# Gram blocks and inverses of a chunked delta rule: transposed on VectorE instead of by PE's identity matmuls

**Profiler page.** How to read it: one execution, slowest core, us unless ns; L and a number is a source line. 1 busy time by engine, 2 the same in 40 slices (tenths; PEclk the granted TensorE clock), 3 DMA queues, 4 the chain that set the end, 5 groups by cost and what they waited for, 6 DMA issues and landing times. The chain is left out here.

```text
span 4776.3 us, 135635 instructions
## 1 busy us (share of the span) xinstructions
PE 4273.0 (89%) x50498; PEld 3248.0 (68%) x50498; DVE 2877.3 (60%) x5179; ACT 2280.3 (48%) x4908; POOL 1883.9 (39%) x3632
## 2 busy tenths in 40 slices
PE   6999999999999999999999999849899899996666
PEld 4666666666666666666666666638788888886555
DVE  3566666666666666666666666546567567664555
ACT  2455555555555555555555555423333333332333
POOL 3355555555555555555555555422122122110000
PEclk7899999999999999999999999955555555556666
DMA  6546465555646464655556464142232232211221
GB/s 91 63 69 84 68 83 69 82 71 79 81 68 86 66 85 68 82 69 82 70 80 79 70 85 62 40 110 51 60 70 55 60 73 52 67 36 54 70 65 57
DMA packets 724089, 336.24 MB, mean 70 GB/s; under 512 B 570332, under 2 KB 663604, under 8 KB 723404
## 3 DMA queue, kind: packets, MB, share of 16 engines
q1 hardware_dynamic: 723788, 331.75, 44.2%
HBM read 197.34 MB, written 134.25 MB: 69 GB/s over the span
## 5 line engine op out<-in xcount | busy, mean ns | idle before, releaser
L1144 DVE TENSOR_TENSOR hs<-gl,P 128x544 f32<-128x544 f32 x512 | 368.2, 719 | 530.7 <-PE P L655 530.7
L1113 DVE TENSOR_REDUCE nmx<-P 91x3 f32<-91x816 f32 x512 | 512.5, 1001 | 213.0 <-PE P L530 205.6
L566 PE MATMUL P<-x,w_s 128*128 128x272 f32 x2048 | 584.2, 408 | 0.0
L573 PE MATMUL P<-hs,w_s 128*128 128x272 f32 x2048 | 579.9, 407 | 0.0
L911 ACT ACTIVATE gl<-P,vec_s 128x272 f32<-128x272 f32 x1024 | 436.7, 482 | 252.1 <-PE P L566 249.3
L1554 POOL TENSOR_TENSOR gram<-gram,mask_s 128x512 f32<-128x512 f32 x136 | 184.9, 1360 | 825.6 <-ACT gram L1479 825.6
L930 ACT ACTIVATE pT<-P 91x816 f32<-91x816 f32 x512 | 433.3, 846 | 81.0 <-PE P L545 50.6
L680 POOL TENSOR_TENSOR nparts<-nmx,ones_s 91x3 bf16<-91x3 f32 x512 | 102.2, 200 | 911.3 <-DVE nmx L1113 833.2
L566 PEld LDWEIGHTS P<-x,w_s 128*128 128x128 f32 x2048 | 359.3, 190 | 109.2 <-issue 28.0
L573 PEld LDWEIGHTS P<-hs,w_s 128*128 128x128 f32 x2048 | 350.2, 190 | 55.8 <-issue 14.3
L1613 DVE TENSOR_TENSOR inv<-inv,tmp 128x62 f32<-128x62 f32 (+15 forms) x527 | 344.1, 653 | 19.9 <-DVE tmp L1611 1.9
(11 more groups left out here) (201 smaller groups left out, 8592.2 us busy)
## 6 DMA issues: line engine op xcount, KB each, us to landing
kin<-feat_d SPq DMA_DIRECT2D x68, 768.0 KB, 8.8
feat_d<-feat SPq DMA_DIRECT2D x128, 318.5 KB
xb<-in_x SPq DMA_DIRECT2D x64, 429.0 KB, 8.1
qk_d<-parts SPq DMA_DIRECT2D x512, 51.0 KB, 7.0
feat_d<-feat SPq DMA_DIRECT2D x64, 315.0 KB
qs<-qk_d SPq DMA_DIRECT2D x64, 204.0 KB, 4.5
ks<-qk_d SPq DMA_DIRECT2D x64, 204.0 KB, 4.7
rd<-read_d SPq DMA_DIRECT2D x192, 45.5 KB
```

The source lines that it names most:

```text
L566: last = mm(P[:, 2 * (e % 2) + k, 0:L], w1_s[:, e, k * D:(k + 1) * D], x2[:, p, :], start=True, stop=True)
L573: last = mm(P[:, 7, 0:L], w2_s[:, e, k, :], hs[:, e, k, :], start=False, stop=(e == E1 - 1 and k == 1))
L1113: V.tensor_reduce(nmx[:, h % 2, :], P[0:RT, 0:2, 0:3 * HALF].rearrange("p a (t c) -> p t a c", t=3), AX.XY, ALU.max, negate=True).then_inc ...
L1144: V.tensor_tensor(hs[:, e, :, :], gl[:, e % 2, :, :], P[:, 4 + e % 2, 0:L].unsqueeze(1).to_broadcast([128, 2, L]), ALU.mult)\
```

**Old kernel.**

| what | value |
|---|---|
| time, median of 3 runs | 4772.27 us (4768.89 to 4775.56) |
| time of the profiled execution, its span | 4778.1 us, 4776.3 us |
| PE busy over the span | 89% |
| VectorE (DVE) busy over the span | 60% |
| 3700 to 4300 us, inside the memory stage: PE, DVE, ScalarE, GpSimd busy | 550.45, 385.81, 208.45, 114.62 of 600 us |
| the same stretch: granted TensorE clock | 0.55 of full |
| first and last inverse update of the solve | 3183.9 and 4324.7 us |

**Task.**

```python
q = dpfp((x @ Wq).reshape(S, B, HEADS, DK))          # S = 64 steps, B = 272 positions, 8 heads, 32 features
k = dpfp((x @ Wk).reshape(S, B, HEADS, DK))
v = (x @ Wv).reshape(S, B, HEADS, DK)
beta = sigmoid((x @ Wg).reshape(S, B, HEADS, 1))
def step(W, qkvb):
    qi, ki, vi, bi = qkvb
    v_exist = einsum('bhvk,bhk->bhv', W, ki)
    W = W + einsum('bhv,bhk->bhvk', bi * (vi - v_exist), ki)
    return W, einsum('bhvk,bhk->bhv', W, qi)
_, outs = scan(step, W0, (q, k, v, beta))
```

**Change tried.** VectorE now turns the blocks itself with its 32x32 block transpose, SBUF to SBUF: `lower` in four transposes of 32 partitions x 2048 elements (input read at a stride of 128 elements), `turn_inverse` in one of 128 x 2048 (output written at a stride of 32 elements). PE's `inverse` and `lower` (128 and 128 small matmuls a sub-block) and the copies out of PSUM by ScalarE and VectorE are gone. `unit` no longer clears `inv` and sets its diagonal: it fills `inv` with the product of `low` and a constant mask (`below`, minus one under the diagonal), which is the solve's step for s = 0, so the solve starts at s = 1 and its pairs of operations are 30 instead of 31, over s instead of s + 1 columns. The sign that the copies out of PSUM gave is now in the mask and in `subtract`.

```diff
-    SOLVE_STEPS = 2 * (SUB - 1)
+    SOLVE_STEPS = 2 * (SUB - 2)
+            sp.dma_start(below_s[:, :, :], below).then_inc(consts2_in, 16)
@@ PE
-            def lower(n, b):
...
-            def inverse(n):
...
             def first(n, r, b, c):
                 if c == 0:
                     pe.wait_ge(v_loaded[b], (r + 1) * 32)
-                    pe.wait_ge(invT_even, (n + 1) * 2)
-                    pe.wait_ge(invT_odd, (n + 1) * 2)
-                    if inside(n + 1):
-                        pe.wait_ge(low_even, (n + 2) * 2)
-                        pe.wait_ge(low_odd, (n + 2) * 2)
+                    pe.wait_ge(invT_ready, n + 1)
+                if known(n, 1):
+                    pe.wait_ge(o_ready, (n - 1) * QUADS + c + 1)
...
-                inverse(n)
-                if inside(n + 1):
-                    lower(n + 1, (f + 1) % RING)
@@ ScalarE
-                take_inverse(n)
-                if inside(n + 1):
-                    take_low(n + 1)
@@ VectorE
+            def lower(n, b):
+                dve.wait_ge(gram_out, (n + 1) * PAIRS)
+                for q in range(4):
+                    f, col = slice(SUB * q, SUB * (q + 1)), SUB * (q % 2)
+                    V.transpose(low[f, :, :, :].rearrange("p t c s -> p c t s"),
+                                gram[f, b, :, :, :, col:col + SUB].rearrange("p (c a) g h t -> p c t (a g h)", c=QUADS))\
+                     .then_inc(low_ready, 1)
             def unit(n):
...
-                units.link(V.memset(flat, 0.0))
-                units.link(V.memset(flat[:, 0::2 * SUB + 1], 1.0))
+                dve.wait_ge(low_ready, (n + 1) * 4)
+                V.tensor_tensor(inv[:, :, :, :], low[:, :, :, :],
+                                below_s[:, :, :].unsqueeze(2).to_broadcast([128, SUB, 2, SUB]), ALU.mult)\
+                 .then_inc(inv_set, 1)
+                flat = inv[:, :, :, :].rearrange("p t c s -> p (t c s)")
+                dve.wait_ge(inv_set, n * 3 + 1)
+                V.memset(flat[:, 0::2 * SUB + 1], 1.0).then_inc(inv_set, 1)
                 V.memset(flat[:, SUB::2 * SUB + 1], 1.0).then_inc(inv_set, 1)
             def solve(n):
...
-                for s in range(SUB - 1):
-                    shape = [128, SUB - 1 - s, 2, s + 1]
+                for s in range(1, SUB - 1):
+                    shape = [128, SUB - 1 - s, 2, s]
...
+            def turn_inverse(n):
+                if known(n, 1):
+                    dve.wait_ge(u2_mm, n * QUADS)
+                V.transpose(invT[:, :, :].rearrange("p (c q) t -> p c t q", c=QUADS),
+                            inv[:, :, :, :].rearrange("p t c s -> p c t s")).then_inc(invT_ready, 1)
             def period(n, r, f):
+                unit(n)
                 solve(n)
-                take_inverse(n)
+                turn_inverse(n)
                 if inside(n + 1):
-                    unit(n + 1)
-                    take_low(n + 1)
+                    lower(n + 1, (f + 1) % RING)
```

More of the change, by code:

```diff
@@ L1174, in _, with memory @@
             schedule(Round())
-def memory(nc, feat_d, ident, read_mask, read_d):
+def memory(nc, feat_d, ident, read_mask, below, read_d):
     f32 = mybir.dt.float32
@@ L1182, in memory @@
     QUADS = PAIRS // 4
-    NT = SUB // 2
-    SOLVE_STEPS = 2 * (SUB - 1)
+    SOLVE_STEPS = 2 * (SUB - 2)
     ctx = ExitStack()
@@ L1202, in memory @@
         inv = sb("inv", [128, SUB, 2, SUB])
+        below_s = sb("below_s", [128, SUB, SUB])
         tmp = sb("tmp", [128, SUB * SUB // 2])
@@ L1220, in memory @@
         gram_masked = sem("gram_masked")
[L1221 to L1224, removed]
         inv_set = sem("inv_set")
+        low_ready = sem("low_ready")
+        invT_ready = sem("invT_ready")
         solve_step = sem("solve_step")
-        inv_tr = sem("inv_tr")
-        invT_even = sem("invT_even")
-        invT_odd = sem("invT_odd")
         u1_mm = sem("u1_mm")
@@ L1309, in turn @@
                     pe.wait_ge(kqt_ready, n * PAIRS + p)
-                if p == 0 and known(n, 1):
-                    pe.wait_ge(low_even, n * 2)
-                    pe.wait_ge(low_odd, n * 2)
                 if p % 4 == 0:
@@ L1447, in period @@
                             turn(n + 1, s + 1)
-                inverse(n)
-                if inside(n + 1):
-                    lower(n + 1, (f + 1) % RING)
-            pe.wait_ge(consts2_in, 32)
+            pe.wait_ge(consts2_in, 48)
             pe.wait_ge(psum_set, 2)
@@ L1458, in _ @@
                     turn(0, s + 1)
-            lower(0, 0)
             periods(pe, period)
@@ L1480, in take_gram @@
                     .then_inc(gram_out, 1)
[L1482 to L1492, removed]
             def take_u1(n, r, f, c):
@@ L1541, in _ @@
                 take_gram(0, 0, s)
-            take_low(0)
             periods(act, period)
@@ L1568, in period @@
                         mask(n + 1, (f + 1) % RING, s)
-            pool.wait_ge(consts2_in, 32)
+            pool.wait_ge(consts2_in, 48)
             for s in range(PAIRS):
@@ L1581, in _ @@
             chain = Chain(dve, solve_step, SOLVE_STEPS)
-            units = Chain(dve, inv_step, 2)
-            def unit(n):
[L1586 to L1589, removed]
-                units.link(V.memset(flat, 0.0))
-                units.link(V.memset(flat[:, 0::2 * SUB + 1], 1.0))
-                units.end()
-                V.memset(flat[:, SUB::2 * SUB + 1], 1.0).then_inc(inv_set, 1)
@@ L1602, in solve @@
             def solve(n):
                 chain.start(n)
-                dve.wait_ge(inv_set, n + 1)
-                dve.wait_ge(low_even, (n + 1) * 2)
-                dve.wait_ge(low_odd, (n + 1) * 2)
-                for s in range(SUB - 1):
-                    shape = [128, SUB - 1 - s, 2, s + 1]
[L1609 to L1613, removed]
@@ L1614, in solve @@
-                chain.end()
[L1616 to L1620, removed]
+                dve.wait_ge(inv_set, (n + 1) * 3)
+                for s in range(1, SUB - 1):
+                    shape = [128, SUB - 1 - s, 2, s]
+                    under = slice(s + 1, SUB)
+                    step = tmp[:, 0:(SUB - 1 - s) * 2 * s].rearrange("p (t c s) -> p t c s", c=2, s=s)
+                    chain.link(V.tensor_tensor(step, low[:, under, :, s:s + 1].to_broadcast(shape),
+                                               inv[:, s:s + 1, :, 0:s].to_broadcast(shape), ALU.mult))
+                    chain.link(V.tensor_tensor(inv[:, under, :, 0:s], inv[:, under, :, 0:s], step, ALU.subtract))
@@ L1629, in _ @@
             V.memset(P[:, :, :], 0.0).then_inc(psum_set, 1)
             V.memset(u2[:, :, :, :, :], 0.0).then_inc(psum_set, 1)
-            dve.wait_ge(consts2_in, 32)
-            unit(0)
-            take_low(0)
+            dve.wait_ge(consts2_in, 48)
+            lower(0, 0)
             periods(dve, period)
@@ L1899, in early_fusion @@
 def early_fusion(nc, x, txt, tok_w, pos, vecs, wqkv, wo, wr, br, w1, w2, b2, wp, wo1, wg, bg, we, be,
-                 ident, tri, expert_rows, read_mask, expert_numbers, out):
+                 ident, tri, expert_rows, read_mask, below, expert_numbers, out):
     f32 = mybir.dt.float32
@@ L1905, in early_fusion @@
     images(nc, x, txt, tok_w, pos, vecs, wqkv, wo, wr, br, w1, w2, b2, wp, ident, tri, expert_rows, h2_d, feat_d)
-    memory(nc, feat_d, ident, read_mask, read_d)
+    memory(nc, feat_d, ident, read_mask, below, read_d)
     experts_out(nc, read_d, h2_d, vecs, wo1, wg, bg, we, be, ident, expert_numbers, out)
@@ L1948 @@
         ("read_mask", np.tile(np.triu(np.ones((B, B), np.float32)), (2, 1))),
+        ("below", np.broadcast_to(-np.tri(SUB, k=-1, dtype=np.float32), (128, SUB, SUB))),
         ("expert_numbers", np.arange(E2, dtype=np.float32).reshape(1, E2)),
```

**After the run.** Run time went down by 2.5%.

The kernel takes 4650.31 us (median of four runs, 4649.7 to 4651.35), against 4770.58 us before (also four runs): a ratio of 0.9747, 95% interval 0.973 to 0.9763. The profiled execution took 4649.7 us, its span is 4647.8 us.

What follows compares the result with a forecast made beforehand. VectorE was to bound the memory stage at 58.5 us a cycle (solve 39.4, Gram transposes 11.1, unit 3, inverse 4.1, some contention). Against 69.5 us this saves 11 us, over 16 cycles 176 us: 4595 us, range 4520 to 4710.

Steps and rivals of the forecast that it cites:

- PE loses 16.7 us a sub-block, and the time falls: Memory stage, end of each sub-block: identity matmuls and waits for VectorE's copies, 16.7 us, leave PE.
- VectorE becomes the bound, and PE waits a few us at `first`: Memory stage: VectorE does transposes, unit, solve and transpose in series, 58.5 us a cycle; PE waits a few us.
- PE's floor is about 52.8 us: Memory stage: PE's interleaved stages, 3733.33 to 3786.11 us, are what remains of its cycle, about 52.8 us.
- The solve takes 39.4 us after its shortening: VectorE's solve: 39.9 us busy, some 2 us more with gaps, about 2.5 us less for shorter steps: 39.4 us.
- Four Gram transposes of 2.8 us each, 11.1 us: VectorE, before unit: four transposes on 32 partitions each, costing as much as four full passes, 11.1 us.
- The inverse's transpose 4.1 us, `unit` 3 us: VectorE, around the solve: unit 3 us, turning the inverse 4.1 us at the price of a strided output.
- 0.9 us of contention: VectorE's cycle in the memory stage: some contention raises the sum from about 57.6 to 58.5 us.
- The cycle before is 69.5 us, and 16 cycles gain alike: Memory stage: one cycle, 3716.64 to 3786.11 us, is 69.5 us; 11 us saved in each of 16, 176 us.
- Slower, if transposes with strided reads cost 6.5 us each: VectorE's five transposes: 32.5 us together, cycle 75 us, time near 4860 us; chance of a slower kernel 0.09.
- About 4530 us, if they are as fast as dense passes: VectorE's transposes: at the speed of dense passes, PE's floor is near and the time about 4530 us.

**Why the prediction was right, and where it missed.**

The forecast was 4595 us in a range of 4520 to 4710; measured were 4650.31 us. The direction and the mechanism came out as said, the gain was 120 us instead of 176.

- *PE loses 16.7 us a sub-block, and the time falls.* Right. The mean cycle of the memory stage fell from 68.65 to 60.59 us, and 16 cycles of 8.06 us are the 129 us by which the two profiled spans differ (128.5 us; 120.3 us between the medians). This is the main cause of the measured outcome: the identity matmuls, and the waits for the copies of their results, stood in series with PE's other work and are gone.
- *VectorE becomes the bound, and PE waits a few us at `first`, its step that needs the turned inverse.* Right. In the trace VectorE is busy 959 of 1000 us without waiting for another engine, and PE goes on 0.3 to 0.5 us after the transpose of the inverse in every sub-block; it waits some 7 us a cycle there. Two runs show it from both sides: without the four Gram transposes (14.7 us less for VectorE) the mean cycle fell to 54.4 us and the time to 4545.01 us; with the longer solve put back (2.5 us more for VectorE) the mean cycle rose to 63.09 us and the time to 4698.85 us.
- *PE's floor is about 52.8 us.* Too low: 56.3 us in the middle of the stage, as the run without the Gram transposes shows. The one cycle read for it had a single gap of 1.58 us between PE's instructions; the run has gaps of up to 8.1 us, the longest once in three sub-blocks. The forecast didn't suffer from it, because VectorE's cycle stayed above this floor.
- *The solve takes 39.4 us after its shortening.* Right: 37.6 us busy and 2.1 us of gaps, 39.7 us.
- *Four Gram transposes of 2.8 us each, 11.1 us.* This is the step that failed. They take 3.66 us each, 14.7 us together, 3.6 us a cycle more than forecast. The forecast priced them as a plain pass of 2048 elements, from a 512-element pass with contiguous output at 0.69 us, and kept the price of strided access (1.03 us for 512) for the inverse alone, whose output is strided. But the Gram transposes read at a stride, and here a strided input cost as much (3.66 us) as a strided output (3.64 us). With contiguous rows on both sides all five transposes took 2.30 to 2.31 us, the mean cycle 55.4 us, and the kernel 4566.08 us.
- *The inverse's transpose 4.1 us, `unit` 3 us.* A little high: 3.64 us, and 2.6 us with the gaps. With 0.9 us of contention allowed and not needed, these gave back part of the miss by luck: VectorE's mean cycle is 60.59 us and not 58.5, 2.1 us more, 33 us over 16 cycles.
- *The cycle before is 69.5 us, and 16 cycles gain alike.* The cycle was read well, fifteen took 69.8 us each. But the last one, with no next sub-block to prepare, took 51.5 us before and 53.7 us after and gained nothing. The mean of all 16 is 68.65 us, which takes another 14 us from the gain. The remaining 8 us of the 55 between 4595 and 4650.31 us are no fault of a term: the profiled execution of the kernel before was that much slower than its median.
- *Slower, if transposes with strided reads cost 6.5 us each.* This rival named the right side of the access and put it at nearly twice its size; no run shows 6.5 us.
- *About 4530 us, if they are as fast as dense passes.* That doesn't follow from the forecast's own sum: with 2.8 us for all five, VectorE's cycle is still some 56.4 us, and the time some 4560 us. The run with contiguous rows took 4566.08 us.

The Trainium skill bears on the failed step in two places. The Trainium skill, "Vector Engine (DVE) Microarchitecture Reference", section 3.8, says of the transpose that it is "Pipelined to sustain one element per cycle per lane". The trace agrees where rows are contiguous: 2.30 us for 2048 elements, the pace of the element-wise product of that length, 2.29 us. With one strided side it doesn't: 3.64 to 3.66 us. The Trainium skill, "SBUF — State Buffer", section "Door 1: The DMA port swizzle", speaks of 16-byte lines in this memory and of a penalty for each access that moves to another line. The runs agree with the direction: at strides of 128 and of 512 bytes the same transposes took 1.58 to 1.59 times as long as with contiguous rows. That this penalty is the mechanism is not shown.

So of the 13.6 us between the cycle before (69.9 us in the middle twelve cycles) and the floor of PE's chain (56.3 us), the change gained 8.8 us and stands at 61.1 us. The missing 4.8 us are VectorE's work beyond PE's. Contiguous rows alone, in a run that otherwise kept the work, brought the cycle to 56.2 us, the floor. And of the gain of 8.06 us in the mean cycle the shorter solve made 2.5 us: with it undone and the transposes kept the kernel took 4698.85 us.

**What to carry to other kernels.**

Work that is moved from the engine that bounds to one that stands idle must be priced as a chain: the receiver's whole cycle, not its idle share, decides, and here it passed the giver's by 4.8 us (61.1 against 56.3 us). Before pricing an instruction from a row of the trace, match its access on both sides, input and output, to that row's; a stride on either one counted here. And a transpose on 32 partitions took as much time as one on 128 (2.30 and 2.31 us with contiguous rows), so four quarter passes are four passes.

**What the runs showed of the hardware.**

- VectorE's 32x32 block transpose of 2048 fp32 elements per partition takes 2.30 us with contiguous rows, 3.66 us when it reads at a stride of 512 bytes, and 3.64 us when it writes at a stride of 128 bytes.
- It takes that time on 32 partitions as on 128 (2.30 and 2.31 us with contiguous rows), and four in a row on four different groups of 32 partitions did not overlap: 14.74 us for four.
- Each time GpSimd runs an instruction during the solve shown here, a VectorE operation beside it takes 0.94 to 1.09 us more. The kernel after, GpSimd first, then VectorE:

```profile
3758.88 1.48 POOL L1493 TENSOR_TENSOR gram<-gram,mask_s 128x512 f32<-128x512 f32 x1 [9.01 <-ACT gram L1434]
```

```profile
3759.28 1.61 DVE L1549 TENSOR_TENSOR tmp<-low,inv 128x480 f32<-128x480 f32 x1
3760.92 0.66 DVE L1551 TENSOR_TENSOR inv<-inv,tmp 128x480 f32<-128x480 f32 x1
```

In the solve that starts at 3740.58 us eight operations are lengthened in this way, about 7.8 us of VectorE's cycle, and each begins while GpSimd has an instruction running (six passes over Gram blocks and two that make `r`). That is a coincidence in the trace; no run took GpSimd's work away to test it. The Trainium skill, "SBUF — State Buffer", section "A bandwidth-pool intuition that's wrong (but worth ruling out)", holds that contention among the engines is structural, a lock on a port, and not a share of bandwidth. The rows fit that: of two neighbours of 480 elements the one beside GpSimd's 1.48 us takes 1.61 us, and the other its usual 0.66 us.
